# Issuing a kernel's weight loads from ScalarE's queue, with a new order of steps

**Profile.** One profiled execution on the slowest core, in us unless ns is written; L12 is line 12 of the kernel. 1 busy time (PEld: TensorE's weight loads), 2 busy tenths in 40 slices (PEclk: granted clock), 3 DMA queues, 4 the chain that ended last, 5 costly groups with the idle time before them and its releaser, 6 DMA issues.

```text
span 205.4 us, 3841 instructions
## 1 busy us (share of the span) xinstructions
PE 191.1 (93%) x1411; PEld 141.8 (69%) x1411; DVE 165.3 (80%) x397; ACT 136.1 (66%) x216; POOL 112.9 (55%) x79
## 2 busy tenths in 40 slices
PE   7897998799999989999999999899999999999990
PEld 2565566456556765666577558499888996997990
DVE  4367948887797899869999799999998999636533
ACT  0586999851659987993769799845966346915600
POOL 4002448659009896999969975857597331201010
PEclk9999999699999999999999999999999999999999
DMA  6999999970000000000000000000020002001102
GB/s 213 282 268 271 311 387 226 218 144 3 0 3 0 0 0 3 0 0 5 0 0 2 3 2 0 0 3 2 3 78 0 3 9 72 0 0 51 31 2 78
DMA packets 15835, 13.72 MB, mean 67 GB/s; under 512 B 10133, under 2 KB 14633, under 8 KB 15817
## 3 DMA queue, kind: packets, MB, share of 16 engines
q1 hardware_dynamic: 15520, 13.42, 24.6%
q10 hardware_dynamic: 296, 0.06, 0.2%
HBM read 9.47 MB, written 1.61 MB: 54 GB/s over the span
## 4 chain that ended last, share of the span: by engine, by line
PE 69%; DMA 9%; ACT 8%; DVE 5%; SPq 3%; issue 3%; POOL 1%; DVEq 0%; ACTq 0%
PE pair L1461 16%; PE pair L1590 14%; PE pair L1404 10%; PE pair L1569 8%; DMA arena<-in_x_dram 6%; PE pair L1580 5%; PE pair L1553 4%; PE pair L1415 4%; PE pair L1421 3%; DMA x_l<-arena 3%; SPq L401 3%; PE pair L1503 2%; DVE arena L1099 2%; DVE arena L1061 1%; ACT ring_T L631 1%
## 5 line engine op out<-in xcount | busy, mean ns | idle before, releaser
L1099 DVE TENSOR_TENSOR_SCAN arena<-inside,arena 128x784 f32<-128x784 f32 x16 | 33.1, 2083 | 0.0
L1461 PE MATMUL pair<-x_h,aw_h 128*128 128x392 f16 x88 | 29.3, 333 | 0.7 <-ACT x_l L721 0.7
L1590 PE MATMUL pair<-dnT,arena 128*98 128x256 f16 x256 | 29.8, 273 | 0.0
L1461 PE MATMUL pair<-x_h,aw_l 128*128 128x392 f16 x88 | 29.3, 332 | 0.0
L1461 PE MATMUL pair<-x_l,aw_h 128*128 128x392 f16 x88 | 29.2, 332 | 0.0
L1590 PEld LDWEIGHTS pair<-dnT,arena 128*98 128x98 f16 x256 | 28.0, 124 | 0.6
L1404 PE MATMUL pair<-x_h,tokw_hl 128*128 128x392 f16 x96 | 26.4, 343 | 2.0 <-DMA x_l<-arena 2.0
L487 POOL TENSOR_TENSOR arena<-arena,table 128x784 f32<-128x784 f32 x8 | 18.9, 2367 | 15.6 <-DVE arena L1099 15.6
L1569 PE MATMUL pair<-x_h,upT 128*128 128x392 f16 x64 | 21.1, 329 | 0.7 <-DVE kvg L1088 0.6
L1569 PE MATMUL pair<-x_l,upT 128*128 128x392 f16 x64 | 21.1, 329 | 0.0
L769 ACT ACTIVATE pair<-pair 128x784 f32<-128x784 f32 x16 | 13.0, 815 | 11.0 <-PE pair L1569 11.0
(11 more groups left out here) (194 smaller groups left out, 476.7 us busy)
## 6 DMA issues: line engine op xcount, KB each, us to landing
arena<-in_x_dram SPq DMA_DIRECT2D x6, 784.0 KB, 7.5
out_dram<-aw_f SPq DMA_DIRECT2D x8, 196.0 KB
up_f<-in_L_ffn_w_up_dram SPq DMA_DIRECT2D x1, 1024.0 KB, 10.1
dn_f<-in_L_ffn_w_down_dram SPq DMA_DIRECT2D x1, 1024.0 KB, 12.1
tokw_f<-in_L_tok_W_dram SPq DMA_DIRECT2D x1, 768.0 KB, 4.4
aw_f<-in_L_attn_Wg_dram SPq DMA_DIRECT2D x1, 512.0 KB, 7.8
aw_f<-in_L_attn_Wpv_dram SPq DMA_DIRECT2D x1, 256.0 KB, 7.2
aw_f<-in_L_attn_Wk_dram SPq DMA_DIRECT2D x1, 256.0 KB, 8.0
```

Source lines behind the costliest of these rows:

```text
L1099: nc.vector.tensor_tensor_scan(m, inside[:, :], u, 0.0, ALU.mult, ALU.add).then_inc(done, 1)
L1461: ins = mm(images(o), w[:, at:at + 128], v, start=(n == 0), stop=(n == total - 1))
L1590: ins = mm(tiles(DOWN_AT[g])[:, t, :], ghl[:, f, a, t * TT:(t + 1) * TT], dnT[:, f, :], start=(f == 0 and a == 0 and t % 2 == 0), stop=(f ...
```

**Timings so far.**

| what | value |
|---|---|
| median of 3 runs | 207.37 us (206.4 to 207.65) |
| time of the profiled execution | 207.13 us |
| its span | 205.4 us |
| busy: PE, PEld, DVE, ACT, POOL | 191.1, 141.8, 165.3, 136.1, 112.9 us |
| PE idle ahead of an embedding, released by the DMA x_l<-arena | 2.0 us |
| PE idle ahead of a pixel transpose, released by POOL's sorting | 1.6 us |
| DMA queue of SyncE and its traffic | 13.42 MB, 24.6% of 16 engines |

**Reference program.**

```python
h = patches(x) @ W.T + b                                  # 1568 tokens x 256, from 768 pixels each
x = layernorm(h)
pos = cumsum of cos/sin(pos_phases) * (x @ Wpv), read back with the same cos/sin
key = tanh(x @ Wk) * pi
gate = sigmoid(gelu([x, shift(x)] @ Wg1) @ Wg2)
kv = cumsum of cos/sin(shift(key)) * gate * (x @ Wkv), read back with cos/sin(key), / sqrt(cumsum(gate))
bw = softmax(gelu(x @ Wb1) @ Wb2)
h = h + x + layernorm(bw[0] * pos + bw[1] * kv) @ Wo + bo
# feed-forward with ternary weights (sign(w) where |w| > half of the mean |w|):
x = rms_norm(layernorm(h))
h = h + rms_norm(gelu(x @ up_t.T)) @ down_t.T
```

**Modification.** The eight loads of the weights other than the embedding's leave SyncE's list and are issued by ScalarE, behind its second pair of head copies. The order of the steps of all four computing engines is new, with the explicit waits that hold TensorE's order, and so are the PSUM pairs that the steps use. No step does other arithmetic; one of the matmuls that only keep TensorE busy is left out (7 to 6).

```diff
@@ SyncE @@
             for half in range(HALVES):
                 for c in range(C):
                     load_x(half, c)
-            for w, s, k, b in ((Wg1, G1, 4, 0), (Wpv, PV, 2, 1), (Wk, KEY, 2, 1), (Wkv, KV, 2, 2), (Wb1, BH, 2, 2),
-                               (Wo, WO, 2, 3)):
-                n = k * w.shape[1]
-                sp.dma_start(aw_f[:, s * 256:s * 256 + n].rearrange("p (k m) -> p k m", k=k),
-                             w.rearrange("(k p) m -> p k m", p=128)).then_inc(aw_loaded[b], 16)
-            sp.dma_start(up_f[:, :].rearrange("p (f d) -> p f d", f=FC),
-                         w_up.rearrange("(f p) d -> p f d", p=128)).then_inc(up_loaded, 16)
-            sp.dma_start(dn_f[:, :].rearrange("p (h f) -> p h f", h=DH),
-                         w_down.rearrange("(h p) f -> p h f", p=128)).then_inc(dn_loaded, 16)
             for c in range(C):
                 for piece, ready, count, dst in ((0, x_sorted[c], 2, x_h), (1, x_split[c], 1, x_l)):
@@ ScalarE @@
+            def load_weights():
+                for w, s, k, b in ((Wg1, G1, 4, 0), (Wpv, PV, 2, 1), (Wk, KEY, 2, 1), (Wkv, KV, 2, 2), (Wb1, BH, 2, 2),
+                                   (Wo, WO, 2, 3)):
+                    n = k * w.shape[1]
+                    act.dma_start(aw_f[:, s * 256:s * 256 + n].rearrange("p (k m) -> p k m", k=k),
+                                 w.rearrange("(k p) m -> p k m", p=128)).then_inc(aw_loaded[b], 16)
+                act.dma_start(up_f[:, :].rearrange("p (f d) -> p f d", f=FC),
+                             w_up.rearrange("(f p) d -> p f d", p=128)).then_inc(up_loaded, 16)
+                act.dma_start(dn_f[:, :].rearrange("p (h f) -> p h f", h=DH),
+                             w_down.rearrange("(h p) f -> p h f", p=128)).then_inc(dn_loaded, 16)
...
             tokw_heads(2)
+            sort_pixels(0, 1)
             x_heads(0, 0)
-            sort_pixels(0, 1)
             x_heads(0, 1)
+            load_weights()
             x_heads(0, 2)
             x_heads(0, 3)
             x_heads(0, 4)
             pixel_heads(0)
             x_heads(0, 5)
+            scale_weights(0)
             pixel_heads(1)
-            phase_sines()
+            scale_weights(1)
+            weight_heads(0)
             pixel_heads(2)
-            scale_weights(0)
-            scale_weights(1)
             scale_weights(2)
...
@@ TensorE @@
             x_transposes(0, 0)
+            x_transposes(0, 1)
+            keep_warm(P67[:, 1, :], 6)
+            x_transposes(0, 2)
             pe.wait_ge(tokw_done, 3)
-            x_transposes(0, 1)
-            keep_warm(P67[:, 1, :], 7)
-            x_transposes(0, 2)
             x_transposes(0, 3)
-            pe.wait_ge(x_rest, 4)
+            embed(1, 0)
+            embed(1, 1)
             x_transposes(0, 4)
+            embed(1, 2)
+            x_transposes(0, 5)
+            pe.wait_ge(x_rest, 8)
+            vector_columns()
+            embed(1, 3)
+            pe.wait_ge(x_rest, 10)
             embed(0, 0)
             embed(0, 1)
-            pe.wait_ge(x_rest, 6)
-            x_transposes(0, 5)
             embed(0, 2)
-            pe.wait_ge(x_rest, 8)
-            vector_columns()
-            pe.wait_ge(x_rest, 10)
-            embed(1, 0)
-            embed(1, 1)
+            embed(1, 4)
             embed(0, 3)
-            embed(1, 2)
-            embed(1, 3)
-            embed(1, 4)
             embed(0, 4)
-            pe.wait_ge(x_rest, 12)
-            phase_tables()
             embed(0, 5)
             embed(1, 5)
             output_bias()
             h_to_T(0)
             h_to_T(1)
-            embed(3, 0)
...
+            embed(2, 0)
+            embed(2, 1)
+            embed(2, 2)
+            embed(2, 3)
...
```

More of the change, by code:

```diff
@@ L341, in vit_block_program @@
         BIASED_BY_POOL = (0, 1,)
-        TOKW_AT = (P45[:, 0, :], P67[:, 0, :], P23[:, 0, :])
+        TOKW_AT = (P01[:, 0, :], P01[:, 1, :], P67[:, 0, :])
         VEC_AT = P67[:, 0, :]
[L344 to L347, removed]
+        TABLE_AT = P01[:, 0, :]
+        BIAS_AT = P45
+        THR_AT = (P45[:, 0, :], P45[:, 1, :])
+        TERN_AT = (P01[:, 0, :], P01[:, 1, :], P23[:, 0, :], P23[:, 1, :])
         X_AT = (P01, P23, P45, P67, P23, P45)
[L349 to L366, removed]
+        EMBED_AT = (P23, P01, P01, P45)
+        HT_AT = (P67, P23, P67, P23)
+        X1_AT = (P67, P23, P67, P67)
+        G1_AT = (P23, P45, P45, P67)
+        KEY_AT = (P01, P67, P45, P23)
+        PV_AT = (P01, P45, P23, P45)
+        KV_AT = (P01, P45, P23, P45)
+        POS_AT = (P01, P45, P45, P23)
+        KVT_AT = (P67, P01, P67, P67)
+        Z_AT = (P67, P01, P45, P23)
+        WO_AT = (P01, P01, P67, P01)
+        X2_AT = (P67, P23, P67, P01)
+        GRAM_AT = (P67, P01, P45, P45)
+        DOWN_AT = (P01, P45, P23, P67)
+        BH_AT = (P23[:, 0, :], P01[:, 0, :], P01[:, 1, :], P67[:, 1, :])
+        GATE_AT = (P23[:, 1, :], P01[:, 1, :], P23[:, 1, :], P67[:, 0, :])
+        LOGIT_AT = (P01[:, 0, :], P01[:, 0, :], P45[:, 1, :], P23[:, 0, :])
+        UP_AT = ((P67, P01, P23, P45), (P23, P45, P23, P01), (P23, P45, P01, P67), (P01, P45, P01, P23))
         block = ctx.enter_context(nc.Block())
@@ L522, in _ @@
             weight_rests(1)
+            weight_rests(2)
             pow_rstd(0)
             pow_rstd(1)
-            weight_rests(2)
             bias_res(0)
@@ L528, in _ @@
             bias_res(1)
+            pow_rstd(2)
             pos_products(0, 0)
             pos_products(0, 1)
-            pow_rstd(2)
             pos_sum(0)
             shifted_key_terms(0, 0)
+            pow_gc(0)
+            shifted_key_terms(0, 1)
+            kv_products(0, 0)
             pow_rstd(3)
-            shifted_key_terms(0, 1)
-            pow_gc(0)
-            kv_products(0, 0)
             kv_products(0, 1)
+            kv_sum(0)
             pos_products(1, 0)
-            kv_sum(0)
+            shifted_key_terms(1, 0)
             pos_products(1, 1)
+            shifted_key_terms(1, 1)
             pos_sum(1)
-            shifted_key_terms(1, 0)
-            shifted_key_terms(1, 1)
+            kv_products(1, 0)
             pow_gc(1)
-            kv_products(1, 0)
+            kv_products(1, 1)
             pow_z(0)
-            kv_products(1, 1)
             kv_sum(1)
+            shifted_key_terms(2, 0)
             pos_products(2, 0)
-            shifted_key_terms(2, 0)
+            shifted_key_terms(2, 1)
             pos_products(2, 1)
-            shifted_key_terms(2, 1)
             pow_h2(0)
             pos_sum(2)
+            kv_products(2, 0)
+            pow_z(1)
+            kv_products(2, 1)
             pow_gc(2)
[L557 to L561, removed]
             kv_sum(2)
             pow_h2(1)
+            shifted_key_terms(3, 0)
+            pos_products(3, 0)
+            shifted_key_terms(3, 1)
             pos_products(3, 1)
+            kv_products(3, 0)
             pos_sum(3)
-            shifted_key_terms(3, 1)
             pow_ss(0)
-            kv_products(3, 0)
+            kv_products(3, 1)
             pow_z(2)
-            kv_products(3, 1)
             pow_gc(3)
@@ L794, in _ @@
             x_heads(0, 5)
+            scale_weights(0)
             pixel_heads(1)
-            phase_sines()
+            scale_weights(1)
+            weight_heads(0)
             pixel_heads(2)
-            scale_weights(0)
-            scale_weights(1)
             scale_weights(2)
             h_bias(0)
-            weight_heads(0)
+            h_bias(1)
             weight_heads(1)
             weight_heads(2)
-            h_bias(1)
             weight_sums(0)
-            weight_heads(3)
             weight_sums(1)
@@ L810, in _ @@
             normalise_h(1)
+            weight_heads(3)
+            h_bias(2)
             x1_heads(0)
+            phase_sines()
             ternary_copies(0, 0)
-            h_bias(2)
+            h_bias(3)
+            ternary_copies(0, 1)
             gelu_g1(0, 0)
             gelu_g1(0, 1)
-            h_bias(3)
+            ternary_copies(1, 0)
+            normalise_h(2)
+            ternary_copies(1, 1)
             gelu_bh(0)
-            gates(0)
             tanh_key(0)
             key_magnitudes(0)
+            gates(0)
+            key_sines(0)
             x1_heads(1)
-            key_sines(0)
-            normalise_h(2)
+            x1_heads(2)
             exps(0)
[L825 to L828, removed]
+            scale_pos(0)
             gelu_g1(1, 0)
@@ L831, in _ @@
             gelu_bh(1)
+            normalise_h(3)
+            tanh_key(1)
             gates(1)
-            scale_pos(0)
-            tanh_key(1)
+            key_magnitudes(1)
+            key_sines(1)
+            exps(1)
             denominator_squares(0)
[L836 to L839, removed]
             gelu_g1(2, 0)
+            z_heads(0)
             gelu_g1(2, 1)
-            z_heads(0)
+            tanh_key(2)
+            gelu_bh(2)
```

(330 more changed lines are left out.)

12 lines of the change are left out of this document (removed).

**Effect.** The edit cost 4.6% of the run time.

| what | before | after |
|---|---|---|
| median of 4 runs each | 207.51 us (206.4 to 207.94) | 216.67 us (215.78 to 217.12) |
| ratio after to before | | 1.0455, 95% interval 1.0408 to 1.0503 |
| span of the profiled execution | 205.4 us | 214.8 us |
| PE busy | 191.1 us | 192.6 us |
| mean granted clock of the profiled execution | 0.991 | 0.968 |

A forecast was written before the change was run, and what follows sets the result against it. The prediction took TensorE as the bound, busy 191.1 of 205.4 us, with only its idle time and lost clock to win. 207.4 - 3.7 + 1.5 gave about 205 us, forecast as 205.0, range 202.0 to 210.0 us.

The forecast's parts named there:

- the price of the issues: Eight weight-load issues on ScalarE behind x_heads(0, 1): estimated 4.6 to 8 us of ScalarE time, less idle; 1.5 us charged.
- cover: TensorE hides some of ScalarE's issue time with embeddings moved forward; first half's embeddings end at 31 to 32 us.
- The way that the prediction named for the other side: Full queue holds ScalarE until about 24 us, TensorE starves, transposes start after 26 us: 211 us; slower by over 1%: 0.25.
- The gain of 3.7 us: At 35 to 45 us, the 2.05 us wait for transposing DMAs and 1.7 us of clock loss go: up to 3.7 us.
- The clock's part of the gain: TensorE's granted clock of 0.78 and 0.88 at 35 to 45 us recovers: 0.22 and 0.12 of 5 us, 1.7 us.
- counted as nothing: Rest of the new order: no effect counted, as TensorE stands still only 3.7 us between 45 and 200 us.

**Why the prediction was wrong.**

**The outcome.** The prediction was 205.0 us, in a range of 202 to 210 us; the kernel took 216.67 us, 4.55% more than before (207.51 us).

**The main cause: ScalarE was held in its own DMA issues.** It issued eight weight loads between its early head copies (the copies of the transposed pixels to float16), and the queue took the last of them only as rows of the earlier ones were moved. The issues lasted from 12.02 to 24.60 us, ScalarE idled 10.62 us, TensorE waited 9.0 us for the copy behind them and then ran at half clock up to about 34 us. With the same bytes read in 1024 long rows in place of 3072 short ones (they land in another order, so that kernel's output is not the block's), the issues took 4.2 us and the kernel 209.5 us (1.0145 of the kernel before, in place of 1.0455): about 6.3 us of the 9.2 us. With the loads put back on SyncE and the new order kept it took 210.03 us (1.0185), which puts the hold at 5.5 us. With the issues moved to ScalarE in the old order, a hold of 9 us showed too, but the times lay between 207.97 and 214.56 us (206.45 us before), so its price there stays open.

**The step that failed first: the price of the issues.** The prediction took SyncE's own sum for the same eight issues, 8.2 us, as the upper end, 4.6 to 8 us, and charged 1.5 us for it after cover; the issues took 12.6 us and cost the kernel 5.5 to 6.3 us. In its sum the 4.19 us of the last issue, as seen on SyncE, was the most that the hold could be. That was a wait for the queue to empty, and its length depends on what stands in the queue and on how fast that is moved. Issued 5 us earlier, while pixel loads were still sharing the DMA engines, the last three issues took 1.70, 3.78 and 4.49 us; that this sharing is what made them longer than on SyncE is argued and was not tested. The Trainium skill, page "DMA: Bandwidth & Descriptors", section "Issuing engines are not separate DMA queues", says that issuing from several engines saves only the sequencer's time, "which is usually small relative to the DMA itself". By that rule the move could do little either way; here the eight issues took 12.6 us of the sequencer's time, as long as single loads took to land (9.2 to 13.3 us), and the measurement decides.

**The cover was overrated.** The first half's embeddings were forecast to end at 31 to 32 us, as before. TensorE had two embeddings and one set of transposes to do behind the hold and was out of work at 17.3 us; the embeddings ended at 41.2 us, and the transposing transfers started at 35.30 us in place of 26.05 us. The way that the prediction named for the other side, ScalarE held until about 24 us, is what happened, to within a microsecond (24.60 us); its time, 211 us, was 5.7 us short.

**The gain of 3.7 us was not there.** The prediction had read the late pixel transposes, and the 2.0 us that TensorE waited for them, as an effect of the weights ahead of them in SyncE's queue. In the kernel after that wait is gone only because TensorE itself came late. The clock's part of the gain was also counted too high: 0.22 and 0.12 of 5 us each, though TensorE was busy 2.95 us of the first 5, and its idle time there was counted already; 0.22 * 2.95 + 0.12 * 5 is 1.2 us, not 1.7. In the run with long rows SyncE's queue held no weights and ScalarE was idle only 2.36 us ahead of its third pair of copies; the first transposing transfer was issued at 23.76 us, 2.3 us sooner, but it and the next took 5.88 and 3.83 us to issue, as before (5.15 and 4.07), and TensorE still waited 3.5 us. The same section of the Trainium skill states that DMAs of all engines end up on the same 16 DMA engines and interleave; the trace agrees with it in that these transfers took as long to issue with the weights' traffic on the other queue.

**The new order was counted as nothing and cost about 3.8 us.** With the order alone the kernel took 210.03 us. The last embedding ended at 52.35 us against 52.56 us before, with 5.2 us of waiting for transposed pixels in place of 2.0 us, 1.5 us of idle saved ahead of them, and fewer other steps done by then (TensorE busy 44.05 us against 46.69 us). Over the whole span TensorE was idle 17.1 us against 14.3 us. In the profiled execution the largest single difference behind the embeddings is clock: 0.83 at 60 to 80 us, by estimate 3.1 us. That is no fixed part of the order: in the run with long rows, which has the same order, the clock was 1.00 there. Over the runs the mean granted clock was 0.980 to 0.986 against 0.989 to 1.000. Taking the second half's embeddings channel by channel in that order brought nothing (1.0207). Which of the many moved steps makes the new order slower stays open, and also why it holds the clock less well.

**The clock's share stays loose.** The half clock behind the gap was put at 3.8 us, from TensorE's busy time at 25 to 30 and 30 to 35 us and the clock missing there (0.50 * 3.69 + 0.39 * 5). With filler matmuls in the gap the stage after it came 3.1 us sooner and one run took 213.15 us, but three took 216.3 to 216.8 us; the traced one of 216.26 us lost clock elsewhere.

**What to carry to other kernels.**

Price a DMA issue by what is still in its queue, in rows, and not by its own duration in a profile: an issue that lasts 4 us is a wait, and it belongs on an engine that has nothing else to do. If a compute engine has to issue loads, issue few rows, or stop before the queue fills: here six loads of 1792 rows passed without a hold, eight of 3072 rows took 12.6 us to issue, and the same bytes in 1024 rows 4.2 us. Moving loads to another queue did not give the other transfers free DMA engines here; look first at whether the traffic itself is the limit.

**What the runs showed of the hardware that was not expected.**

- The time to issue followed the number of rows at equal bytes: the eight loads took ScalarE 12.6 us to issue when its queue moved 3.86 MB in 3496 packets, and 4.2 us when it moved them in 1448.
- Two transposing transfers with no weight load ahead of them in their queue took 5.88 and 3.83 us to issue while the weights' traffic ran on another queue; issued once that traffic was over, at 35.30 us, the first two took 1.55 and 1.91 us.
- The granted clock is not cured in one place: with the gap of 17 to 26 us filled it stayed at 1.0 there, and was lower at 50 to 55 us (0.75), after 5 us in which TensorE was busy 3.04 us, and at 80 to 85 us (0.68), after 5 us in which it was busy 4.11 us.
